# Two square roots of the attention's denominator, moved ahead of the normalised rows in ScalarE's order

### What is the reference?

```python
h = layernorm(patches @ w_tok + b_tok) * gamma + beta         # per image: 196 x 192
hn = layernorm(h)
q, k, v = split(hn @ w_qkv)                                    # heads folded into channels
q, k = q / norm(q, axis=tokens), k / norm(k, axis=tokens)
D_inv = 1 / (N + q * k.sum(axis=tokens))
y = v * k * (q * k * D_inv)                                    # per head and channel
h = h + y @ w_attn + b_attn
h = h + ffn(layernorm(h))                                      # a second loop of the kernel
```

### What was edited?

In ACT's step of the first loop, `attention_roots(n - 6)` is placed before `normalise_h1(n - 4, n - 1)` instead of after it. Nothing else differs.

```diff
                 if on(2) or on(8):
                     sqrt_of_var(n - 1)
+                if on(6):
+                    attention_roots(n - 6)
                 if on(4):
                     normalise_h1(n - 4, n - 1)
-                if on(6):
-                    attention_roots(n - 6)
```

### Where does the old version spend its time?

One profiled execution on the slowest core, in us unless ns is written; L12 is line 12 of the kernel. 1 busy time (PEld: TensorE's weight loads), 2 busy tenths in 40 slices (PEclk: granted clock), 3 DMA queues, 4 the chain that ended last, 5 costly groups with the idle time before them and its releaser, 6 DMA issues.

```text
span 1284.9 us, 39457 instructions
## 1 busy us (share of the span) xinstructions
PE 1084.0 (84%) x12640; PEld 1011.6 (79%) x12640; DVE 968.3 (75%) x3118; ACT 782.9 (61%) x2300; POOL 802.0 (62%) x953
## 2 busy tenths in 40 slices
PE   0689999999999999997751129999999999999998
PEld 0678888888888988886631128999999999999998
DVE  2458777878778778778458887877788878888884
ACT  2367777777777777775427605555555555555554
POOL 3457767767767767764100027777777777777773
PEclk9889999999999999999655558999999999999999
DMA  6776776766776767760000015555555555555553
GB/s 131 173 186 158 177 171 165 182 166 165 179 169 168 182 163 166 182 151 19 1 0 0 1 32 159 167 170 167 168 169 171 168 167 168 170 168 168 169 166 110
DMA packets 167610, 183.44 MB, mean 143 GB/s; under 512 B 30795, under 2 KB 149046, under 8 KB 167574
## 3 DMA queue, kind: packets, MB, share of 16 engines
q1 hardware_dynamic: 142998, 107.47, 34.6%
q0 software_dynamic: 24576, 75.52, 20.1%
HBM read 158.93 MB, written 14.35 MB: 135 GB/s over the span
## 4 chain that ended last, share of the span: by engine, by line
issue 30%; POOL 18%; PE 14%; DVE 13%; ACT 9%; DMA 9%; SPq 3%; DVEq 1%; ACTq 1%; POOLq 0%
POOL arena L566 16%; DMA arena<-ffn_table,index 8%; DVE stats L799 3%; PE ps L1271 2%; PE ps L1234 2%; PE ps L1272 2%; DVE tab_rows L923 2%; SPq L411 1%; DVE index L1133 1%; PE ps L1237 1%; PE ps L1235 1%; PE ps L1236 1%; DVE fresh L871 1%; PE ps L1239 1%; ACT act_junk L641 1%
## 5 line engine op out<-in xcount | busy, mean ns | idle before, releaser
L566 POOL DMA_INDIRECT arena<-ffn_table,index x384 | 390.4, 1017 | 228.3 <-issue 218.6
L510 POOL TENSOR_TENSOR work<-arena,work 128x1568 f16<-128x1568 f32 x64 | 203.9, 3186 | 100.4 <-ACT work L601 100.4
L755 ACT ACTIVATE work<-ps 128x392 f16<-128x392 f32 x192 | 95.5, 497 | 198.5 <-PE ps L1240 144.4
L1215 PE MATMUL ps<-wtok_l,work 128*98 128x192 f16 x768 | 193.0, 251 | 0.0
L1214 PE MATMUL ps<-wtok_h,work 128*98 128x192 f16 x768 | 192.8, 251 | 0.0
L1216 PE MATMUL ps<-wtok_h,work 128*98 128x192 f16 x768 | 192.8, 251 | 0.0
L1434 PE MATMUL ps<-arena,work 128*98 128x192 f16 x768 | 189.7, 247 | 2.2 <-DVE work L1155 1.4
L1436 PE MATMUL ps<-arena,work 128*98 128x192 f16 x768 | 188.9, 246 | 0.0
L1435 PE MATMUL ps<-arena,work 128*98 128x192 f16 x768 | 188.9, 246 | 0.0
L747 ACT ACTIVATE work<-ps 128x768 f16<-128x768 f16 x192 | 148.0, 809 | 13.6 <-PE ps L1407 10.3
L592 ACT ACTIVATE hn<-resid,ln 98x192 f32 (+1 forms) x128 | 63.0, 539 | 100.4 <-DVE ln L821 100.4
(11 more groups left out here) (229 smaller groups left out, 3620.4 us busy)
## 6 DMA issues: line engine op xcount, KB each, us to landing
arena<-in_x_dram SPq DMA_DIRECT2D x384, 196.0 KB, 3.8
work<-work SPq DMA_DIRECT2D x192, 49.0 KB, 1.9
out_dram<-fresh SPq DMA_DIRECT2D x64, 147.0 KB
arena<-ffn_table,index POOLq DMA_INDIRECT x384
ffn_table<-tab_rows SPq DMA_DIRECT2D x32, 144.0 KB, 3.7
wm_in<-in_L_ffn_w_mfc_dram SPq DMA_DIRECT2D x32, 72.0 KB, 3.1
wf_a<-in_L_ffn_w_proj_dram SPq DMA_DIRECT2D x32, 48.0 KB, 2.8
wf_b<-in_L_ffn_w_proj_dram SPq DMA_DIRECT2D x32, 24.0 KB, 2.7
```

The lines of the kernel that those rows point to most:

```text
L510: pool.tensor_tensor(x_l[0:KX, p, :, :, :], by_pairs(p), x_h[0:KX, p, :, :, :], ALU.subtract).then_inc(x_l_ready, 1)
L566: pool.indirect_dma_start(gathered[g][:, s, :], None, table, bass.IndirectOffsetOnAxis(index[g % 2][:, s:s + 1], 0)).then_inc(rows_in[g], 16)
L1215: nc.tensor.matmul(o, x_h[:, p, j // 2, half, j % 2], wtok_l[:, j, :], start=False, stop=False)
```

### How fast was the old version?

| | before |
|---|---|
| three runs | 1287.07 us median (1285.73 to 1288.8) |
| profiled execution | 1286.92 us, span 1284.9 us |
| PE, busy share of the span | 84% |
| DVE | 75% |
| ACT | 61% |
| POOL | 62% |
| window 60 to 560 us (first loop): PE, DVE, ACT, POOL busy | 467.39, 392.09, 369.36, 354.16 us of 500 |
| granted TensorE clock in that window | 0.99 |

### What did the forecast say?

It took a new ACT and POOL ring to bound the first loop: 17.80 us per pair against 17.56, 7 us more over about 29 pairs, less half a microsecond at most. Forecast 1294 us, between 1288 and 1299.

### Faster or slower?

About level: a run takes 0.32% more time than it did.

| | before | after |
|---|---|---|
| median of 11 runs each | 1286.75 us (1284.84 to 1290.74) | 1291.9 us (1287.19 to 1295.41) |
| ratio, 95% interval | | 1.0032 (1.0021 to 1.0044) |
| profiled execution, span | 1286.92 us, 1284.9 us | 1292.26 us, 1290.2 us |

The change made the kernel slower by 0.32%, 5 us. In the profiled executions ACT's first instruction behind the first loop (`router`) started at 654.9 us before and at 659.3 us after: 4.4 of the 5.3 us by which the spans differ were lost by the end of the first loop.

A forecast was written before the change was run, and what follows sets the result against it.

The forecast's parts named there:

- A ring through DVE: First loop, old order: DVE waits about 1.04 us per image for denominators, PE about 1.0 us per pair behind it; 17.56 us.
- the shortened ring: First loop: the ring through DVE without normalise_h1's 0.9 us, about 16.6 us per pair, hidden behind the ACT and POOL ring.
- Before, normalise_h1 ran while POOL was on its way to roots_in: First loop, old order: normalise_h1 overlapped POOL's way to roots_in; after the change it stands behind the wait for it.
- another ring closes between ACT and POOL: First loop, new order: high_x, low_x to roots_in, roots, normalise_h1, next high_x; 8.90 us per image, 17.80 per pair.
- its 1.59 us from high_x to low_x: Ring between ACT and POOL: term from high_x's start to low_x's start, 417.70 to 419.29.
- its 6.15 for POOL's stretch: Ring between ACT and POOL: term from low_x's start to the end of roots_in, 419.29 to 425.44.
- 0.08 for the handover from POOL to ACT: Ring between ACT and POOL: about 0.08 us, estimated from the 0.07 us gap between high_x's end and low_x.
- Two turns take 17.80 us against 17.56: First loop: 0.24 us more per pair over about 29 pairs, 7 us more; the drained end returns half a microsecond at most.
- If POOL's stretch to roots_in gets shorter by some 0.5 us: First loop, strongest way to the other side: ACT's wait vanishes, up to PE's 26.9 us won, about 1262 us.
- the later normalised rows hold PE: First loop, rival named with the experiments: normalised rows come later and hold PE; no chance given.
- DVE's longer wait for the denominators: First loop, rival named with the experiments: this wait, grown from 58.1 to 63.2 us, sets the loop; no chance given.

### Why was the prediction right?

**The main cause, as measured.** In the new order three pieces of ACT's work, the two roots, normalise_h1 (which normalises a later image) and high_x (which rounds the next image, and which POOL's next step needs), stand in every step behind the wait for roots_in, the product at the end of POOL's step. High_x, POOL's step from its first instruction low_x to roots_in, the roots, normalise_h1 and the next high_x close a ring of 8.90 us with no slack in it. The loop of two steps has one in which ACT also makes a piece of a table (the table step) and one without (the other step), and the ring met them differently: the table step fell from 9.30 to 8.81 us and the other step rose from 8.25 to 8.90. That is 0.16 us more per pair of images, about 4.6 us over the loop, where the kernel became 5 us slower (1286.75 to 1291.9, ratio 1.0021 to 1.0044).

The two differences can be read from the rows. Before, normalise_h1 waited for DVE and not for the roots; it started 0.16 us behind the second of POOL's two affine instructions (a layer norm's scale and shift) in the other step, and 1.29 us behind it in the table step, where DVE has the table's instructions to do first. After, it starts 0.99 us behind it in both, since POOL's copy, its two products and the roots come between; and the two roots, 0.19 us, no longer stand between normalise_h1 and high_x. 0.99 - 0.16 - 0.19 is 0.64 us lost, 1.29 - 0.99 + 0.19 is 0.49 won.

Runs with parts of the change bear this out. With the new order in the table steps alone the kernel took 1277.67 us, 11.8 us less than before; in the other steps alone 1305.15 us, 15.7 us more. With the full change and POOL's two products moved ahead of its 0.5 us copy, so that roots_in comes earlier, the other step fell from 8.90 to 8.44 us and the kernel to 1278.61 us.

**Step by step.**

- *A ring through DVE, which waits for the denominators, with PE waiting behind it, closes the old loop; the change takes 0.9 us out of it.* Right in part. DVE was in the old ring, and the table steps got 0.49 us shorter. But the rows show another link in it than DVE's wait for the denominators: POOL held up DVE's last instructions ahead of normalise_h1. In the other step `ln`, the scale and shift that normalise_h1 applies, took 0.91 us instead of 0.17 and ended 0.02 us behind POOL's affine instruction, so DVE had come to it some 0.7 us before it could go on; in the table step DVE went on when POOL's copy ended, and with that copy moved behind POOL's two products in the kernel before, the table steps fell from 9.31 to 9.03 us on average. So POOL was in the old ring too. PE's wait for DVE fell from 26.9 to 16.9 us though the loop got longer. That the shortened ring falls to 16.6 us per pair of images is shown by no run.
- *Before, normalise_h1 ran while POOL was on its way to roots_in.* Right for the other step, where roots_in ended at 417.21 us, after normalise_h1 had started at 416.62. Not so in the table step, where it ended at 407.90, ahead of normalise_h1 at 408.37. That is why one step lost and the other won.
- *With the roots first, another ring closes between ACT and POOL, 8.90 us per image.* Right, in mechanism and size. After the change its turn can be followed with no slack: 1.71 us from high_x to low_x, 6.08 to the end of roots_in, 0.03 to the roots, 0.21 to normalise_h1, 0.87 to the next high_x, 8.90 in the other step; 8.81 in the table step, where low_x starts 1.62 us behind high_x. ACT waited 117.8 us for roots_in, for which it had waited 0.4 us before, and POOL 113.8 us for high_x. That the sum of 8.90 was met to the hundredth in the other step is luck: its 1.59 us from high_x to low_x was 0.12 too short there, and its 6.15 for POOL's stretch and 0.08 for the handover from POOL to ACT were together 0.12 too long.
- *Two turns take 17.80 us against 17.56, 0.24 x 29 = 7 us more.* A little too large: 17.71 were measured in the stretch shown, because the table step's turn is 8.81. The kernel was forecast at 1294 us and took 1291.9.
- *If POOL's stretch to roots_in gets shorter by some 0.5 us, up to 26.9 us are won, about 1262* (1287 less 26.9 is 1260). It did not get shorter by itself: 6.07 and 6.15 us in the two steps before, 6.08 after. Shortened by an edit, with POOL's two products ahead of its copy, it brought 1278.61 us, 10 us under the kernel before: in the table steps normalise_h1 then waited for DVE, whose table instructions POOL held, and they stayed at 8.8 us.

**The rivals.** That the later normalised rows hold PE is refuted by the trace after: PE's transposes waited for them twice, 2.2 us in all, 1.8 of it at the loop's beginning, where they also did before. DVE's longer wait for the denominators, 58.1 to 63.2 us, is close to the 5 us lost but is not the cause. In two of the faster runs that wait had shrunk along with the time (35.7 us with POOL's products moved in the changed kernel, 46.9 with the new order in the table steps alone), so they would fit it. But with the new order in the other steps alone it was 49.4 us, shorter than before, and the kernel 15.7 us slower, and with POOL's products moved in the kernel before it was 59.1 us and the kernel 7.3 us faster. The attempt to take that wait away, by moving DVE's use of the denominators later, could not judge it: it cost 116 us for another reason (below). PE also waited longer for a weight's transfer (`wf_b`, 2.7 to 8.1 us); ACT's wait for PE's transposes fell at the same time from 30.1 to 4.3 us, so PE was not what ACT waited for.

**What the prediction did not see.** It took one sum per image for both steps, and it did not see POOL in the old ring. The gain and the loss sit in different steps, and a change of the order in one of them alone is worth more than either whole order.

### What carries over to other kernels?

Moving an instruction ahead of another on an in-order engine puts everything behind its wait: before the move, sum up the ring that the wait closes (who must run before the awaited value, and what of the moved-past work that runner needs next), and compare it with the ring that is to be shortened. In a loop unrolled by steps of unequal work do the sum for each step; the better order can differ between them. A pair of engines that answer each other in the list of waits, each in nearly every step, was the mark of the ring here. The ring of the kernel before did not show in that way: one of its links was an instruction that was held while it ran, which shows as a longer duration (0.91 us for 0.17) and not as a wait.

### What did the runs show of the hardware?

DVE's instructions with two SBUF inputs were held while POOL's ran. The pair that writes yT took 422 and 407 ns on average in the kernel before, where low_x has not begun or is just beginning; moved to where POOL's 3.2 us low_x runs, it took 2556 and 1131 ns, and the kernel went from 1288.65 to 1405.04 us:

```profile
L858 DVE SCALAR_TENSOR_TENSOR yT_a<-vq,coef,k 128x196 f32<-128x196 f32 x44 | 112.5, 2556 | 1.6
L860 DVE SCALAR_TENSOR_TENSOR yT_b<-vq,coef,k 64x196 f32<-64x196 f32 x44 | 49.8, 1131 | 0.0
```

The Trainium skill's page "SBUF — State Buffer", section "SBUF: two separate sides", says that the pair of SBUF ports that VectorE shares with GpSimd is an exclusive lock, taken also by a VectorE instruction with two SBUF inputs against a GpSimd instruction that reads SBUF: whichever starts first keeps it for its whole instruction and the other blocks. The rows of that run agree: yT_a ended 0.22 us behind low_x's end (412.25 and 412.03), and POOL's next instruction took 1.12 us where it takes 0.99 to 1.00 on average in the other orders. So do the rows of the kernel before, where `ln` (0.17 us in the table step) took 0.91 us and ended 0.02 us behind POOL's affine instruction. What was not expected is how far it reaches here: the two table instructions of DVE took 0.69 us together after the change, 1.08 before it and 1.58 with the roots ahead in the other steps alone, without an edit to either engine's program. A sum that takes DVE's durations from one order is off by 0.4 to 0.9 us per pair in another. Not all of it is lost: with 1.58 us the table step took 9.32 us, with 1.08 us before the change 9.30, since in both DVE went on when POOL's copy ended.
